# Attention and routed feed-forward: projections of batches 2 and 3 in four PSUM banks, with rebuilt instruction orders

**Profile.** How to read it: one execution, slowest core, us unless ns; L and a number is a source line. 1 busy time by engine, 2 the same in 40 slices (tenths; PEclk the granted TensorE clock), 3 DMA queues, 4 the chain that set the end, 5 groups by cost and what they waited for, 6 DMA issues and landing times.

```text
span 78.6 us, 1429 instructions
## 1 busy us (share of the span) xinstructions
PE 73.3 (93%) x458; PEld 62.8 (80%) x458; DVE 53.9 (69%) x136; ACT 47.3 (60%) x99; POOL 23.6 (30%) x61
## 2 busy tenths in 40 slices
PE   4999889998999989999999999999999999999950
PEld 4787387785887856877988898999889998999940
DVE  0025968899777697364498979978755499966670
ACT  1505959999882969889895641744918164066200
POOL 6120388867969960570006000051000000000000
PEclk9999999999999999999999999999999999999999
DMA  1888899981000000009999800000499996500025
GB/s 15 250 242 223 264 393 366 318 354 71 0 4 4 0 4 0 0 7 200 202 233 221 193 20 0 0 0 0 107 204 188 259 214 186 185 0 0 0 72 195
DMA packets 6646, 10.21 MB, mean 130 GB/s; under 512 B 856, under 2 KB 3568, under 8 KB 6640
## 3 DMA queue, kind: packets, MB, share of 16 engines
q1 hardware_dynamic: 6064, 9.73, 45.4%
q10 hardware_dynamic: 576, 0.41, 1.6%
HBM read 4.89 MB, written 1.05 MB: 76 GB/s over the span
## 4 chain that ended last, share of the span: by engine, by line
PE 73%; ACT 12%; DMA 4%; DVE 3%; issue 3%; DVEq 0%
PE bank_up L554 26%; PE bank_dn L681 14%; DMA ctx_in<-in_ctx_t 4%; PE bank_up L566 4%; PE bank_mix L681 4%; PE bank_g L554 4%; ACT prob L355 4%; PE bank_pT L681 3%; PE bank_nT L681 3%; PE bank_g L681 3%; PE bank_mix L603 3%; PE bank_dn L603 2%; PE bank_nT L623 2%; DVE neg_max L829 2%; DVE res L976 1%
## 5 line engine op out<-in xcount | busy, mean ns | idle before, releaser
L424 ACT ACTIVATE h_hi<-scaled 128x512 fp32r<-128x512 f32 x16 | 10.0, 631 | 12.9 <-DVE scaled L952 6.9
L952 DVE TENSOR_TENSOR scaled<-score_all,act 128x512 f32<-128x512 f32 x16 | 10.9, 687 | 5.9 <-DMA score_all<-score_t 3.0
L554 PE MATMUL bank_up<-nT_hi,wup_hi 128*128 128x512 f32 x32 | 13.0, 405 | 0.3 <-ACT act L416 0.2
L554 PE MATMUL bank_up<-nT_lo,wup_hi 128*128 128x512 f32 x32 | 12.7, 397 | 0.0
L554 PE MATMUL bank_up<-nT_hi,wup_lo 128*128 128x512 f32 x32 | 12.7, 396 | 0.0
L959 DVE TENSOR_TENSOR h_lo<-scaled,h_hi 128x512 fp32r<-128x512 f32 x16 | 11.6, 728 | 0.5 <-ACT h_hi L424 0.4
L416 ACT ACTIVATE act<-bank_up,cols_in 128x512 f32<-128x512 f32 x16 | 10.7, 678 | 0.5 <-PE bank_up L554 0.3
L681 PE MATMUL bank_dn<-wdn_hi,h_hi 128*128 128x256 f32 x32 | 8.0, 282 | 0.0
L681 PE MATMUL bank_dn<-wdn_lo,h_hi 128*128 128x256 f32 x32 | 7.9, 279 | 0.0
L554 PEld LDWEIGHTS bank_up<-nT_hi,wup_hi 128*128 128x128 f32 x32 | 6.0, 188 | 2.2 <-issue 1.2
L302 POOL TENSOR_TENSOR wdn_lo<-wdn_in,wdn_hi 128x512 fp32r<-128x512 f32 x2 | 2.6, 1293 | 16.0 <-ACT wdn_hi L367 16.0
(11 more groups left out here) (136 smaller groups left out, 173.5 us busy)
## 6 DMA issues: line engine op xcount, KB each, us to landing
score_all<-score_t SPq DMA_DIRECT2D x16, 256.0 KB, 5.0
res<-in_x_tok SPq DMA_DIRECT2D x4, 256.0 KB, 6.4
xt_in<-in_x_t SPq DMA_DIRECT2D x4, 256.0 KB, 6.8
wup_in<-in_wup SPq DMA_DIRECT2D x2, 512.0 KB, 7.0
wdn_in<-in_wdn SPq DMA_DIRECT2D x2, 512.0 KB, 7.5
out<-res SPq DMA_DIRECT2D x2, 256.0 KB, 2.2
ctx_in<-in_ctx_t SPq DMA_DIRECT2D x3, 128.0 KB, 3.1
out<-res SPq DMA_DIRECT2D x2, 128.0 KB, 1.8
```

The costliest lines, as they stand in the source:

```text
L424: nc.scalar.activation(h_hi[:, i % NB], scaled[:, i % NB], ACT.Copy).then_inc(h_hi_ready, 1)
L554: mm = nc.tensor.matmul(psum, left[a], right[b], start=first and n == 0, stop=last and n == 2)
L952: nc.vector.tensor_tensor(scaled[:, i % NB], score_all[:, h, e], act[:, i % HS], ALU.mult).then_inc(scaled_ready, 1)
```

**Timings so far.**

| what | value |
|---|---|
| time, median of 2 runs | 79.65 us (79.63 to 79.68) |
| the profiled execution's own time | 80.72 us |
| its span | 78.6 us |
| TensorE matmul busy | 73.3 us (93%) |
| VectorE busy | 53.9 us (69%) |
| ScalarE busy | 47.3 us (60%) |
| GpSimd busy | 23.6 us (30%) |
| chain that ended last | TensorE 73%, ScalarE 12%, DMA 4%, VectorE 3% |

**Reference program.**

```python
# x: 4 x 256 x 256, ctx: 4 x 256 x 128 (batch, tokens, width), all float32
n = layernorm(x)
query = einsum('bnc,dc->bnd', ctx, Wq) + bq
key = einsum('bnc,dc->bnd', ctx, Wk) + bk
attention = softmax(einsum('bnd,bmd->bnm', query, key), axis=-1)
x = x + einsum('bln,bmn->blm', n, attention)

xt = layernorm(x)                                  # 1024 tokens x 256
logits = tanh(xt @ Wg1.T) @ Wg2.T                  # 8 experts
scores = softmax of the two largest logits of each token, 0 elsewhere
h = silu(einsum('td,ehd->teh', xt, Wup) + bup)     # 8 experts x 128
down = einsum('teh,eoh->teo', h, Wdown) + bdown
x = x + einsum('te,teo->to', scores, down)
```

**Change tried.** The bank table of the projections changes for batches 2 and 3, and with it the waits of `query_key`, and of `mix`, `turn_norm` and `up`, which reuse these banks. `key(0)` and `key(1)` go from ScalarE to VectorE, as does `query(3)`, and `scale_prob(3, 0)`. The orders of the calls on all four compute engines are written anew; the cut diff shows the table, the waits, and the parts of the orders that the prediction speaks of. The functions' arithmetic and the DMA transfers are as before.

```diff
-        bank_qk = [bank_up, [bank_g, bank_nT], bank_up, bank_up]
+        bank_qk = [bank_up, [bank_g, bank_nT], [bank_mix, bank_up[0]], [bank_up[1], bank_nT]]
...
@@ gpsimd
-            wg1_parts()
             rstd_1(0)
             centre(0)
             rstd_1(1)
             centre(1)
             rstd_1(2)
+            wg1_parts()
             rstd_2n(0)
...
             rstd_1(3)
+            centre(3)
             wup_low(1)
-            centre(3)
             wup_low(2)
...
@@ scalar
             load_context()
             exp_table()
-            key(0)
-            key(1)
             exp(0, 0)
             exp(0, 1)
             key(2)
...
             keep_turned(0)
+            key(3)
             scale_prob(1, 0)
-            query(3)
             scale_prob(1, 1)
             exp(2, 0)
-            key(3)
             exp(2, 1)
             keep_turned(1)
-            scale_prob(2, 0)
             wup_high(0)
             wup_high(1)
+            scale_prob(2, 0)
             exp(3, 0)
-            exp(3, 1)
             normalise(0, 0)
             normalise(0, 1)
             keep_turned(2)
-            wup_high(2)
-            scale_prob(3, 0)
+            exp(3, 1)
             nT_high(0)
             normalise(1, 0)
             normalise(1, 1)
             keep_turned(3)
             nT_high(1)
             gate_tanh(0)
+            silu_table()
+            wup_high(2)
             gate_tanh(1)
-            silu_table()
+            wup_high(3)
             wdn_high(0)
             silu(0)
...
+            score_rows(0)
+            wdn_high(2)
             score_high(0)
-            score_rows(0)
             silu(4)
...
@@ tensor, query_key
                 for j in range(2):
-                    if b >= 2:
-
-                        pe.wait_ge(qk_ready[2 * (b - 2)][j], 1)
+                    if (b, j) == (2, 1):
+                        pe.wait_ge(qk_ready[0][0], 1)
+                    if (b, j) == (3, 0):
+                        pe.wait_ge(qk_ready[0][1], 1)
+                    if (b, j) == (3, 1):
+                        pe.wait_ge(qk_ready[1][1], 1)
...
@@ tensor, mix
+                if b == 0:
+                    pe.wait_ge(qk_ready[2][0], 1)
                 if b == 1:
-                    pe.wait_ge(qk_ready[3][1], 1)
+                    pe.wait_ge(qk_ready[3][0], 1)
...
@@ tensor, turn_norm
                 if b == 0:
-                    pe.wait_ge(qk_ready[1][1], 1)
+                    pe.wait_ge(qk_ready[3][1], 1)
...
@@ tensor, up
                 if i >= 2:
                     pe.wait_ge(act_ready, i - 1)
+                elif i == 0:
+                    pe.wait_ge(qk_ready[2][1], 1)
                 else:
-                    pe.wait_ge(qk_ready[B - 1][i], 1)
+                    pe.wait_ge(qk_ready[3][0], 1)
...
@@ tensor, the order
             bias_rows(0)
             up(7)
+            down_high(0)
             up(8)
-            down_high(0)
             gate(3)
             up(9)
             down_low(0)
+            logits(1)
             down_high(1)
-            logits(1)
             down_low(1)
             down_high(2)
-            up(10)
             down_low(2)
             down_high(3)
+            up(10)
+            up(11)
+            up(12)
             down_low(3)
+            turn_score(1)
             down_high(4)
             down_low(4)
-            up(11)
-            turn_score(1)
             down_high(5)
-            up(12)
+            up(13)
             down_low(5)
             down_high(6)
-            up(13)
             down_low(6)
             down_high(7)
+            up(14)
+            up(15)
             down_low(7)
             bias_rows(1)
             down_high(8)
-            up(14)
             down_low(8)
             down_high(9)
             down_low(9)
-            up(15)
...
@@ vector
+            def key(b):
+
+                dve.wait_ge(d_cols, 16)
+                dve.wait_ge(qk_done, 2 * b + 2)
+                nc.vector.tensor_scalar(qk[:, b, 1], bank_qk[b][1][:, 0:S], bk, None, ALU.add).then_inc(qk_ready[b][1], 1)
+
+
             warm_zeros()
             query(0)
+            key(0)
             query(1)
+            key(1)
             row_max(0, 0)
             row_max(0, 1)
...
             inverse(1, 0)
+            inverse(1, 1)
+            query(3)
             row_max(2, 0)
             row_max(2, 1)
-            inverse(1, 1)
             stats1(2)
+            add_mix(0)
             inverse(2, 0)
-            add_mix(0)
             stats2(0)
+            inverse(2, 1)
             row_max(3, 0)
             row_max(3, 1)
-            inverse(2, 1)
             scale_prob(2, 1)
+            add_mix(1)
             inverse(3, 0)
-            add_mix(1)
             stats2(1)
+            scale_prob(3, 0)
             inverse(3, 1)
```

More of the change, by code:

```diff
@@ L488, in _ @@
             gate_tanh(0)
+            silu_table()
+            wup_high(2)
             gate_tanh(1)
-            silu_table()
+            wup_high(3)
             wdn_high(0)
             silu(0)
+            wdn_high(1)
             normalise(2, 0)
             silu(1)
+            normalise(2, 1)
             gap_tanhs(0)
-            normalise(2, 1)
-            wup_high(3)
             silu(2)
             silu(3)
+            score_rows(0)
+            wdn_high(2)
             score_high(0)
-            score_rows(0)
             silu(4)
             nT_high(2)
-            wdn_high(1)
             normalise(3, 0)
@@ L507, in _ @@
             normalise(3, 1)
-            gate_tanh(2)
[L509 to L513, removed]
+            nT_high(3)
+            h_high(0)
+            wdn_high(3)
+            silu(6)
+            silu(7)
+            gate_tanh(2)
             h_high(1)
+            silu(8)
+            gate_tanh(3)
             h_high(2)
-            gate_tanh(3)
-            silu(8)
+            silu(9)
             h_high(3)
             h_high(4)
-            h_high(5)
-            silu(9)
             silu(10)
             gap_tanhs(1)
-            wdn_high(3)
+            silu(11)
+            h_high(5)
             score_rows(1)
+            silu(12)
             score_high(1)
             h_high(6)
-            silu(11)
             h_high(7)
             h_high(8)
-            silu(12)
+            silu(13)
             h_high(9)
             h_high(10)
-            silu(13)
+            silu(14)
             h_high(11)
+            silu(15)
             h_high(12)
             h_high(13)
-            silu(14)
             h_high(14)
-            silu(15)
             h_high(15)
@@ L1018, in _ @@
             inverse(1, 0)
+            inverse(1, 1)
+            query(3)
             row_max(2, 0)
             row_max(2, 1)
-            inverse(1, 1)
             stats1(2)
+            add_mix(0)
             inverse(2, 0)
-            add_mix(0)
             stats2(0)
+            inverse(2, 1)
             row_max(3, 0)
             row_max(3, 1)
-            inverse(2, 1)
             scale_prob(2, 1)
+            add_mix(1)
             inverse(3, 0)
-            add_mix(1)
             stats2(1)
+            scale_prob(3, 0)
             inverse(3, 1)
-            bd_parts()
             scale_prob(3, 1)
@@ L1037, in _ @@
             stats1(3)
+            bd_parts()
             add_mix(2)
             nT_low(1)
+            add_mix(3)
             stats2(2)
-            add_mix(3)
             keep_logit(0)
@@ L1052, in _ @@
             stats2(3)
+            wdn_low(0)
             score_low(0)
-            wdn_low(0)
             nT_low(2)
@@ L1057, in _ @@
             nT_low(3)
+            h_low(0)
+            wdn_low(1)
             scale(1)
-            h_low(0)
             scale(2)
             h_low(1)
-            wdn_low(1)
-            scale(3)
-            scale(4)
             h_low(2)
             keep_logit(1)
-            h_low(3)
             compare(1)
-            scale(5)
+            scale(3)
             keep_lower(1)
+            scale(4)
             differences(1)
             sum_rank(1)
+            h_low(3)
             h_low(4)
             select(1)
-            scale(6)
             keep_two(1)
@@ L1078, in _ @@
             gap(1)
+            scale(5)
+            scale(6)
             scores(1)
+            h_low(5)
+            h_low(6)
             scale(7)
-            h_low(5)
+            h_low(7)
             score_low(1)
-            h_low(6)
             scale(8)
-            h_low(7)
             scale(9)
+            h_low(8)
+            h_low(9)
             scale(10)
-            h_low(8)
             scale(11)
-            h_low(9)
+            h_low(10)
+            scale(12)
+            h_low(11)
             add_out(0)
-            scale(12)
-            add_out(1)
[L1094 to L1100, removed]
+            h_low(12)
+            scale(13)
+            h_low(13)
+            scale(14)
+            scale(15)
+            add_out(1)
             h_low(14)
```

**Estimate beforehand.** TensorE was taken as the bound. Gains of 0.7 + 0.1 + 0.4 = 1.2 us, less 0.1 us for a new wait, gave 79.65 - 1.1 = 78.55 us, rounded by judgement to 78.4 us, between 77.6 and 79.3 us.

**Outcome.** Change in run time: +1.3%.

The changed kernel is slower. Its median is 81.46 us (80.34 to 82.01, 11 runs) against 80.09 us (79.57 to 80.93, 10 runs) of the kernel before, timed beside it; the ratio is 1.0134 with a 95% interval of 1.0072 to 1.0197, so it lost about 1.1 us of 80.

The account below looks back on a forecast made before the run.

Parts of the forecast that it names:

- TensorE is the bound and only idle time ahead of 28.6 us can be won: From 28.6 to 74.9 us TensorE is busy 46.16 of 46.3 us, so only earlier idle time can be won.
- The hole of 0.7 us before batch 3's projections goes: Batch 3's projections, at 10.04 us with the array free from about 9.3 us, no longer wait for query 2: 0.7 us.
- These 0.7 us pass whole through the relay of TensorE, ScalarE, VectorE and GpSimd to the up products: Between batch 3's projections and the up products, each link can start earlier too, so the 0.7 us pass through.
- Two adds leaving ScalarE give 0.1 us more: Ahead of the up products, ScalarE's queue, which also paces turning, exponentials and normalising, loses two adds: 0.1 us more.
- The table load comes off the way, 0.4 us: The 1.28 us load at 25.97 us is issued during ScalarE's wait for batch 1's gate product; up(2)'s hole closes: 0.4 us.
- 0.1 us for new waits in the dense stretch: In the dense stretch, score broadcasts and down products come earlier with less slack; a new short wait costs 0.1 us.
- its way to a slower kernel: Down products start one up step early, before their inputs land; TensorE stalls about 1.4 us or more; about 80.0 us.

**Why the prediction was wrong.**

The measured outcome, 81.46 us against 80.09 us (ratio 1.0134, 1.0072 to 1.0197) where a gain of more than 1 us was forecast, has two causes of about equal size, and neither is the new banks, which alone made TensorE end 0.41 us sooner. Both are places in the rebuilt orders. Times in traces are counted here from the first energy product, since the traces start unevenly; "TensorE's end" is when its last product is done.

1. **GpSimd's queue.** The rebuilt order puts the split of the gate weight (`wg1_parts`), 0.63 us, directly ahead of the second norm of batch 0, for which ScalarE's normalising and then TensorE's transposes wait. With it back at the start of the queue, and nothing else changed, TensorE ended 0.57 us sooner and the ratio to the kernel before fell from 1.0134 to 1.0025.
2. **ScalarE's queue.** SiLU 13 stands behind `h_high(8)`, a high part that waits 2.20 us for scaled values of the second half; up(15), which was brought forward, needs the bank that this SiLU reads. With SiLU 13 one place earlier TensorE ended 0.55 us sooner and the ratio fell to 1.0046.

The kernel with each of the two undone still holds the other, and no run has both undone. The intervals of these two ratios (0.9964 to 1.0085, and 0.9999 to 1.0094) overlap that of the changed kernel, so it is the traces, one for each kernel, that carry this: the idle time named goes away, and the other part of the trace keeps its length (43.55 against 43.58 us behind the transposes of batch 2 in the first case, +25.61 against +25.66 us up to them in the second).

Point by point:

- *TensorE is the bound and only idle time ahead of 28.6 us can be won.* Right as a reading of the kernel before: 0.14 us of idle time were left behind 28.6 us. It also meant that the tail could only get worse, and it did.
- *The hole of 0.7 us before batch 3's projections goes.* Right: they start 2.80 us after the first energy in place of 3.54 us, and the mix of batch 0 starts 0.86 us sooner.
- *These 0.7 us pass whole through the relay of TensorE, ScalarE, VectorE and GpSimd to the up products.* This is the step that failed first. The relay has a link with little slack: up to the second norm of batch 0 GpSimd worked almost without a break from its first norm on, and was idle for only 0.52 us directly ahead of it. With the banks alone that norm moved by 0.43 us and TensorE's end by 0.41 us, not 0.7. And the order in the same change that puts 0.63 us into that queue, `wg1_parts()` behind `rstd_1(2)`, was printed in the diff and put at nothing, without a reason. Together the norm came 0.23 us later (+9.93 against +9.70) where 0.8 us sooner was assumed. In the kernel before the same move costs only 0.13 us, measured, which is hardly more than such counts differ by; it is the lost slack that makes it dear.
- *Two adds leaving ScalarE give 0.1 us more.* The copies of keys 0 and 1 gave nothing that is clear of noise: with them back on ScalarE the ratio is 1.0131 (1.0042 to 1.0219), and TensorE's end is 0.16 us later in one trace; they had run in ScalarE's idle time. The diff in fact moves three adds off ScalarE, `query(3)` too, and that one was not put back.
- *The table load comes off the way, 0.4 us.* The load did move and the gap ahead of up(2) shrank from 0.38 to 0.11 us by the starts, but the term is about zero. Two more weight roundings (`wup_high(2)` and `wup_high(3)`, 0.64 and 0.63 us) were put between the load and the first SiLU, which starts 21.33 us after the first energy, 21.30 before; and the next SiLU stands behind a normalising that waits 0.35 us for GpSimd, so that up(3) starts 0.56 us after it could. Before, that gap was 0.28 us, so the two gaps together are 0.67 us after and 0.66 us before. This is read from the traces; no run took it apart.
- *0.1 us for new waits in the dense stretch.* Mis-sized: the stretch behind the transposes of batch 2 grew by 0.54 us, and it hangs on a single wait, 0.42 us by the starts: with that wait gone the stretch was 43.08 us, against 43.04 us before. It wasn't at the down products brought forward, where the prediction looked for it (and where its way to a slower kernel lay, a stall of about 1.4 us or more), but at an up product brought forward: up(14) and up(15) now run ahead of down_low(7), and the SiLU that up(15) waits for had got behind the first high part of the second half, whose scaled values VectorE makes only behind `h_low(7)` and `score_low(1)`.

The Trainium skill, "PSUM — Partial Sum Buffer", section "Engine vs sequencer instructions", says that the queues of ScalarE, VectorE and GpSimd are strict first-in, first-out. The traces agree: SiLU 13, whose input was there at about 58.5 us, started at 61.80 us, behind an instruction that waited. So the position of every call in the rebuilt lists is a price to be looked up.

The sum as it should have stood, from these traces: up to the transposes of batch 2 the banks give -0.40 us, the split costs 0.54 us, and all other moves of the head together 0.17 us (the kernel with the split first stands at +25.12 us, the banks alone at +24.95 us; no run takes these moves apart); behind them the tail costs 0.54 us. Together that is +0.85 us, against about 1.1 us in the times.

**What to carry to other kernels.**

Before a gain on the busiest engine is passed down a relay, read the idle time ahead of the next link on every engine of the relay, lightly loaded ones too: the smallest of these slacks caps the gain. When a change reorders queues, walk each in-order queue once and ask of every moved call what stands behind it and what stands ahead of it that may wait; a small instruction in a queue without slack costs about its whole length (0.57 us for 0.63 us here), and a ready one behind a waiting one costs the part of the wait that the busiest engine feels (0.55 us of 2.20 us here).

**What the hardware showed unexpectedly.**

- The start is uneven by up to 1.1 us: across these eight traces the first energy product starts between 5.87 and 6.96 us, though all kernels do the same warm-up products. In the trace of the kernel after, the projections of batch 1 still start 0.43 us apart (5.61 and 6.46 us for two of two), in that of the kernel before 0.21 us, and then both run alike; the profile's granted clock says 1.00 of full rate (2.4 GHz) for the stretch in both. The Trainium skill, "TensorE: Matmul & The Clock Gate", section "Part 1: The HAM clock gate (the "warmup" mystery)", warns that traced events of the clock gate have been unreliable on trn2, and that the number of slow products at a kernel's start varies from run to run; the spacing here, twice as wide at the same column of 1.00, would fit both, though no run here shows the clock itself. The start alone turned the comparison of these two traces by 0.46 us, so they must be counted from a common instruction behind it.
- A VectorE subtraction of 128x512 with both inputs in SBUF took 1.75 us in the run whose tail had the old orders, where the same instruction takes 0.69 us in the kernel before. It started at 35.02 us, inside a like GpSimd instruction that ran from 34.92 to 36.21 us, and ended 0.56 us after it. The kernel after has such a pair too: 1.78 us from 40.99 us, inside a GpSimd instruction of 1.36 us from 40.87 us. The Trainium skill, "SBUF — State Buffer", section "Who interferes with whom", says that such a VectorE instruction contends with a GpSimd one that reads SBUF, and that the port pair they share is an exclusive lock. The rows agree: the two VectorE instructions ended 0.56 and 0.54 us behind the GpSimd ones, not much less than their length alone.
- GpSimd's first norm instruction (128x2) took longer when the split of the gate weight had not run before it: 0.81 to 0.84 us in the five kernels with the split late, 0.71 us in the three with it first. Moving the split alone changed it both ways, 0.84 to 0.71 us in the new kernel and 0.71 to 0.81 us in the old one; the later ones took 0.68 to 0.75 us in all of them. The cause is open.
